# Beginning a feed-forward phase with the last two rows of the attention phase, kept on chip

## The chip, the cores and the metric

One Trainium2 chip, of which the kernel uses one core. The metric is the device time of one execution in microseconds, the median of several runs. The core has five engines that run their own instruction streams and meet at semaphores: TensorE (PE, with its weight loads shown as PEld), VectorE (DVE), ScalarE (ACT), GpSimd (POOL) and SyncE (SP), which here issues every transfer. TensorE's granted clock has two levels in these traces, 2.4 GHz (PEclk 1.00) and 1.2 GHz (PEclk 0.50).

## What is computed

32 rows (B) of 256 positions (S) with 512 channels (D), all float32. First gated cross-attention with 16 heads of 32 channels, rotary embedding on q and k, a causal and a padding mask; then a gated feed-forward layer with integer weights, 1536 hidden channels:

```python
x = x + tanh(g_xattn[0]) * attention(layernorm(x), ctx, ctx, mask, Wq, Wk, Wv, Wo, bo)
x = x + tanh(g_ffn[0]) * ffn(layernorm(x), w_gate, w_up, w_down)

def ffn(x, w_gate, w_up, w_down):          # weights are int32, times 1/127
    gate, up = x @ wg.T, x @ wu.T
    return (silu(gate) * up) @ wd.T
```

## The kernel before

Two phases, one after the other, each a block with an instruction stream per engine. At the end of a block all engines meet at a barrier; all on-chip memory of the first phase is given back, and the second phase's tiles are laid into it. The order of work on every engine is written out by hand.

**Precision.** TensorE multiplies in a rounded format, so each operand is split in two: a rounded part (`..._hi`, mostly by ScalarE) and the rest (`..._lo`, by a subtraction on VectorE or GpSimd), and two or three products are added up.

**Attention phase** (`attention_phase`). `each_batch(body)` goes over the rows; within a row each engine's `body(b)` has 16 steps `s`, one for each head. The work of several rows is interleaved: in row b's steps PE also projects q, v and k of rows b+1 and b+2, turns x of row b+2 (`transpose_x`), and multiplies row b-1's attention output by Wo (`project_along("o", ...)`, line 722, steps 8 to 11). VectorE then adds the residual (`add_residual`, line 613, steps 11 and 12) into `x_res`, which has two buffers, one for even and one for odd rows. SP stores each finished row to `x2_dram` (`store_x2`, line 284). After the last row comes one more `body(Batch(B))`, in which only row B-1's remainder is left: the last two heads' transposes, the last `products`, the output's scaling, rounding and splitting (`scale_out`, `round_out`, `split_out`), the projection and the residual. A head's chain is: `score` on PE, `mask_scores` on VectorE (line 578), `exponentials` on ScalarE (line 408), `transpose_probs` on PE (line 767), a copy by ScalarE or, for every fourth head, by VectorE (`copy_probt`, lines 423 and 589). At the end SP waits until every store has landed (line 308).

SP's order in row b is: the second halves of the stacked k and q (`stack_half`, many small transfers from one place on chip to another), the residual's load (`load_residual`), the next row's stacks and loads, the store of row b-1, the load of ctx.

**Feed-forward phase** (`ffn_phase`). SP loads two constants (lines 897 and 898), then x2's row 0 (`load`, line 910), three weight tiles of 768 KB into `w_stage` (`load_weights`, line 904), x2's row 1, and the other nine weight tiles, each as soon as the stage it takes is free. The 12 hidden tiles are taken in turn, k = 0 to 11. In the first row each weight tile is made ready on the way: ScalarE rounds it (`round_weights`, line 970), VectorE splits it (`split_weights`, line 1010), ScalarE sums the squares of the rest (`check_weights`, line 975; the sums decide whether the later rows need the third product). PE's `gate_up(b, k)` is 24 matmuls in the first row and 16 later (line 1138), `down(b, k)` six and four (line 1150). Between them lie tanh (line 961), silu and the hidden product. The statistics, normalising, transposes (line 1163) and splits of row b+1 are done in the middle of row b; for row 0 they stand ahead of everything, so PE's stream begins with eight transposes. ScalarE's order at the opening is: gate's tanh (line 949), tile 0's rounding, the rounding of x, tile 1's rounding, the check of tile 0, then the loop with tile 2's rounding behind the first tanh.

Of the kernel before, what the change touches and what calls it, by code (L numbers as in the profile page):

```python
# [74 lines left out]
def attention_phase(nc, x, ctx_t, mask, g_xattn, wq_t, wk_t, wv_t, wo_t, bo, cos, sin, causal, ident, x2_dram):  # L75
# [4 lines left out]
    with ExitStack() as ctx:  # L80
# [6 lines left out]
        def sem(name):  # L87
# [11 lines left out]
        x_raw = sb("x_raw", [P, TT, D])  # L99
        x_res = sb("x_res", [P, 2, TT, D])  # L100
        xnt_hi = sb("xnt_hi", [P, KT, S], F32R)
        xnt_lo = sb("xnt_lo", [P, KT, S], F32R)
        ctx_raw = sb("ctx_raw", [P, KT, S])
# [8 lines left out]
        rope_sum = sb("rope_sum", [P, 2, 2, S])  # L112
        rope_sin = sb("rope_sin", [P, 2, 2, S])
# [19 lines left out]
                   probt[:, :, :].rearrange("p n k -> p (n k)")[:, 0:KT * D].rearrange("p (k n) -> p k n", k=KT)]  # L133

# [93 lines left out]
        def _(sp):  # L228
# [52 lines left out]
            def store_x2(b):  # L281
                if b.exists:
                    sp.wait_ge(x2_ready, b.count(TT, TT))
                    sp.dma_start(x2_dram[b.row], x_res[:, b.c, :, :]).then_inc(x2_stored[b.c], 16)

            def body(b):
                stack_half("k", b, 1)
                stack_half("q", b, 1)
                load_residual(b)
                stack_half("k", b + 1, 0)  # L290
                load_x(b + 3)
                stack_half("q", b + 1, 0)
                load_mask(b + 2)
                store_x2(b + -1)
                load_ctx(b + 3)
# [11 lines left out]
            for c in range(2):  # L307
                sp.wait_ge(x2_stored[c], 16 * B // 2)

        @block.gpsimd  # L310
        def _(pool):
# [73 lines left out]
            each_batch(body)  # L385
            body(Batch(B))

        @block.scalar
        def _(act):
# [80 lines left out]
            def body(b):  # L470
                for s in range(H):
# [12 lines left out]
                    if s in (12, 14):  # L484
                        round_out(b, (s - 12) // 2)

# [10 lines left out]
        def _(dve):  # L497
# [117 lines left out]

            def body(b):
                for s in range(H):
                    mask_scores(b, s)
# [25 lines left out]
                    if s == 13:  # L644
                        variance(b + 3)
                    if s == 15:
# [19 lines left out]
        def _(pe):  # L666
# [73 lines left out]

            def score(b, h):
# [50 lines left out]
            def body(b):  # L792
                for s in range(H):
                    score(*b.head(s + 1))
                    transpose_probs(*b.head(s - 2))
                    if s % HG == HG - 1:
                        products(*b.group(s // HG - 1))
                    if s < 4:
# [17 lines left out]
def ffn_phase(nc, x2_dram, g_ffn, w_ffn, ident, out_dram):  # L816
    with ExitStack() as ctx:  # L817
# [16 lines left out]
        xt_hi = sb("ffn_xt_hi", [P, 2, KT, S], F32R)  # L834
        xt_lo = sb("ffn_xt_lo", [P, 2, KT, S], F32R)
# [21 lines left out]
        def turned(b, u):  # L857

            return down_ps[1][0] if b.is_first and u else tr_ps

# [3 lines left out]
        w_loaded = [sem(f"w_loaded{n}") for n in range(3)]  # L864
# [9 lines left out]
        stats_ready = sem("ffn_stats_ready")  # L874
        moments_ready = sem("ffn_moments_ready")
        var_ready = sem("ffn_var_ready")
        rstd_ready = sem("ffn_rstd_ready")
        xn_ready = sem("ffn_xn_ready")
        x_transposed = sem("ffn_x_transposed")
        x_rounded = sem("ffn_x_rounded")  # L880
        x_split = sem("ffn_x_split")
# [10 lines left out]

        block = ctx.enter_context(nc.Block())

        @block.sync
        def _(sp):
# [3 lines left out]
            def load_weights(k):  # L900
                if k >= 3:

                    sp.wait_ge(w_checked, k - 2)
                sp.dma_start(w_stage[:, k % 3, :, :].bitcast(I32), w_ffn[:, k, :, :]).then_inc(w_loaded[k % 3], 16)

            def load(b):
                if b.exists:

                    sp.wait_ge(y_stored, (b + -1).count(16, 0))
                    sp.dma_start(x2[:, b.c, :, :], x2_dram[b.row]).then_inc(x2_loaded[b.c], 16)  # L910

            def store(b):
                sp.wait_ge(y_ready, b.count(TT, TT))
                sp.dma_start(out_dram[b.row], x2[:, b.c, :, :]).then_inc(y_stored, 16)

            load(Batch(0))
            for k in range(3):
                load_weights(k)
            load(Batch(1))
# [13 lines left out]
        def _(pool):  # L933
# [9 lines left out]
            inverse_std(Batch(0))  # L943
# [3 lines left out]
        def _(act):  # L947
            act.wait_ge(consts_loaded, 32)
            nc.scalar.activation(gate[:, :], gate[:, :], ACT.Tanh).then_inc(gate_ready, 1)

            def round_x(b, u):
                if b.exists:
                    act.wait_ge(x_transposed, b.count(2, u + 1))
                    nc.scalar.activation(xt_hi[:, b.c, 2 * u:2 * u + 2, :], turned(b, u)[:, :].rearrange("p (k s) -> p k s", k=2),
# [47 lines left out]
        def _(dve):  # L1002
            dve.wait_ge(gate_ready, 1)

            nc.vector.tensor_scalar(gate[:, :], gate[:, :], DEQ, None, ALU.mult).then_inc(gate_scaled, 1)
# [7 lines left out]
            def statistics(b):  # L1013
                if b.exists:
                    dve.wait_ge(x2_loaded[b.c], b.half_count(16))
# [27 lines left out]
            def split_x(b, u):  # L1043
                if b.exists:
                    dve.wait_ge(x_rounded, b.count(2, u + 1))
                    nc.vector.tensor_tensor(xt_lo[:, b.c, 2 * u:2 * u + 2, :], turned(b, u)[:, :].rearrange("p (k s) -> p k s", k=2),  # L1046
                                            xt_hi[:, b.c, 2 * u:2 * u + 2, :].bitcast(F32), ALU.subtract).then_inc(x_split, 1)
# [25 lines left out]
            first = Batch(0)  # L1073
            statistics(first)
            statistics_there(first)
            aggregate(first)
            variance(first)
            for t in range(TT):
                normalise(first, t)
            split_weights(0)  # L1080
            split_x(first, 0)
            split_x(first, 1)
            split_weights(1)
# [169 lines left out]
```

## Time and profile before

| | |
|---|---|
| median of 3 runs | 2413.91 us (2413.74 to 2414.47) |
| the profiled execution's own time | 2415.12 us |
| its span, first to last instruction | 2413.3 us |
| PE busy | 2331.2 us, 97% |
| DVE, ACT, POOL busy | 60%, 48%, 35% |
| mean granted clock of TensorE | 0.989 of 2.4 GHz |
| attention phase, to the barrier | 0 to 1249.9 us |
| feed-forward phase | 1249.9 us to the end |

Times in the trace are us from the start of the span. The end of one execution lies a little outside its span (2415.12 against 2413.3). An engine's busy share is an average over the two phases; what matters here is the stretch in which one gives way to the other. A row of the timeline may merge several instructions (x4); its bracket gives the idle time of the engine ahead of it and what ended that. In the chain of waits each piece is what the next one waited for, and "issue" is time for which the profile shows no cause.

### The profile page before, as it was taken

To read this page: it belongs to the slowest core of one execution; us is meant where nothing else is said; L and a number is where in the kernel's file an instruction comes from. 1 tells how busy PE (TensorE), PEld (TensorE's weight loads), DVE (VectorE), ACT (ScalarE), POOL (GpSimd) and SP (SyncE) were. 2 spreads that over 40 slices of the span, in tenths; PEclk is the share of its full clock that TensorE was granted. 3 is DMA by queue.
4 is the path that set the end of the run, shared out by engine and by line. 5 is a ranking of instruction groups with operands and counts; after the bars stand their busy time and mean duration, and the time that the engine had idled before them with its cause. 6 is when DMAs were issued, how large, how long until landed. Compare 5 with 4: busy or idle time off the path is not lost. (4 is left out here: it accounts for less than half of the span.)

```text
span 2413.3 us, 51274 instructions
## 1 busy us (share of the span) xinstructions
PE 2331.2 (97%) x17786; PEld 2098.7 (87%) x17786; DVE 1448.3 (60%) x4629; ACT 1159.4 (48%) x3819; POOL 851.0 (35%) x838
## 2 busy tenths in 40 slices
PE   4999999999999999999968999999999999999999
PEld 4888888888888888888748999999999999999998
DVE  3667767776776666666635555555555555555554
ACT  2666666666676676666746222222222222222222
POOL 5766767767667667677410000000000000000000
PEclk9999999999999999999969999999999999999999
DMA  5887788888888888887833000000000000000100
GB/s 158 146 155 146 140 156 141 146 156 142 149 152 142 151 149 138 156 140 146 126 97 111 36 36 27 27 36 36 18 36 36 34 20 36 36 27 27 36 36 18
DMA packets 97411, 223.52 MB, mean 93 GB/s; under 512 B 16512, under 2 KB 21120, under 8 KB 96640
## 3 DMA queue, kind: packets, MB, share of 16 engines
q1 hardware_dynamic: 97152, 220.20, 45.8%
q8 instruction: 146, 2.39, 0.5%
q14 instruction: 113, 0.93, 0.2%
HBM read 85.92 MB, written 33.55 MB: 50 GB/s over the span
## 5 line engine op out<-in xcount | busy, mean ns | idle before, releaser
L961 ACT ACTIVATE th<-gu_ps 128x256 f32<-128x256 f32 x384 | 147.8, 385 | 772.5 <-PE gu_ps L1138 772.5
L1138 PE MATMUL gu_ps<-ffn_xt_hi,ffn_hi 128*128 128x256 f32 x3072 | 499.5, 284 | 7.6 <-issue 5.3
L1138 PE MATMUL gu_ps<-ffn_xt_lo,ffn_hi 128*128 128x256 f32 x3072 | 492.9, 283 | 0.0
L1138 PEld LDWEIGHTS gu_ps<-ffn_xt_hi,ffn_hi 128*128 128x128 f32 x3072 | 443.6, 190 | 37.9 <-issue 8.3
L1052 DVE SCALAR_TENSOR_TENSOR silu<-th,gu_ps 128x256 f32<-128x256 f32 x384 | 161.7, 421 | 499.3 <-ACT th L961 499.2
L408 ACT ACTIVATE prob<-prob,neg_max 128x128 f32<-128x128 f32 (+1 forms) x1024 | 452.2, 445 | 18.7 <-DVE neg_max L578 18.4
L1138 PEld LDWEIGHTS gu_ps<-ffn_xt_lo,ffn_hi 128*128 128x128 f32 x3072 | 423.4, 191 | 0.0
L941 POOL TENSOR_TENSOR ffn_rstd<-ffn_var_eps,ffn_minus_half 128x2 f32<-128x2 f32 x32 | 22.1, 690 | 1088.8 <-DVE ffn_var_eps L1034 1088.8
L423 ACT ACTIVATE probt<-probt_ps 128x384 f32<-128x384 f32 x384 | 188.5, 491 | 350.7 <-PE probt_ps L767 348.5
L578 DVE CUSTOM_DVE_ANT_0 prob<-score_ps,mask_sb 128x128 f32<-128x128 f32 (+1 forms) x1024 | 319.2, 348 | 16.9 <-PE score_ps L752 15.9
L1150 PE MATMUL down_ps<-ffn_hi,hid_lo 128*128 128x512 f32 x768 | 304.2, 396 | 0.0
L1150 PE MATMUL down_ps<-ffn_hi,hid_hi 128*128 128x512 f32 x768 | 302.2, 393 | 0.4 <-DVE hid_lo L1065 0.4
L767 PE MATMUL probt_ps<-identity,prob 128*128 128x128 f32 x1536 | 263.8, 281 | 9.4 <-ACT probt L423 6.1
L408 ACT ACTIVATION_READ_ACCUMULATOR prob<-prob,neg_max 128x1 f32 x1024 | 194.1, 190 | 0.0
L362 POOL TENSOR_TENSOR ot_lo<-out_sb,ot_hi 128x256 fp32r<-128x256 f32 x128 | 94.3, 737 | 272.9 <-ACT ot_hi L468 272.9
L339 POOL TENSOR_TENSOR rope_sum<-rope_sum,rope_sin 128x256 f32<-128x256 f32 x256 | 183.7, 738 | 1.0 <-DVE rope_sin L530 1.0
L589 DVE COPY probt<-probt_ps 128x384 f32<-128x384 f32 x128 | 71.4, 558 | 171.6 <-PE probt_ps L767 171.6
L767 PEld LDWEIGHTS probt_ps<-identity,prob 128*128 128x128 f32 x1536 | 160.8, 142 | 12.1 <-ACT probt L423 8.5
L1065 DVE TENSOR_TENSOR hid_lo<-hid,hid_hi 128x256 fp32r<-128x256 f32 x384 | 162.9, 424 | 2.1 <-PE down_ps L1150 1.2
L699 PE MATMUL proj_ps<-ctx_hi,wk_hi 128*128 128x256 f32 x512 | 155.4, 303 | 6.5 <-POOL ctx_lo L320 4.9
L1150 PEld LDWEIGHTS down_ps<-ffn_hi,hid_hi 128*128 128x128 f32 x768 | 145.9, 190 | 17.1 <-DVE hid_lo L1065 0.9
L1150 PEld LDWEIGHTS down_ps<-ffn_hi,hid_lo 128*128 128x128 f32 x768 | 144.0, 188 | 17.8
(106 smaller groups left out, 5114.0 us busy)
## 6 DMA issues: line engine op xcount, KB each, us to landing
k_stack<-kt_hi SPq DMA_DIRECT2D x256, 128.0 KB, 4.5
q_stack<-qt_hi SPq DMA_DIRECT2D x256, 128.0 KB, 6.0
ctx_raw<-in_ctx_t SPq DMA_DIRECT2D x32, 512.0 KB, 5.2
x_raw<-in_x SPq DMA_DIRECT2D x32, 512.0 KB, 6.7
k_stack<-kt_lo SPq DMA_DIRECT2D x128, 128.0 KB, 4.6
q_stack<-qt_lo SPq DMA_DIRECT2D x128, 128.0 KB, 6.7
x_res<-in_x SPq DMA_DIRECT2D x32, 512.0 KB, 7.0
x_scratch<-x_res SPq DMA_DIRECT2D x32, 512.0 KB, 3.1
```

What stands on the lines that cost most here:

```text
L339: last = nc.gpsimd.tensor_tensor(rope_sum[:, u, odd, :], rope_sum[:, u, odd, :], rope_sin[:, u, 1 - odd, :], ALU.add)
L362: nc.gpsimd.tensor_tensor(ot_lo[:, g, :], out_sb[:, g % 2, :], ot_hi[:, g, :].bitcast(F32), ALU.subtract).then_inc(out_split, 1)
L408: last = nc.scalar.activation(prob[:, h % 4, lo:hi], prob[:, h % 4, lo:hi], ACT.Exp, bias=neg_max[:, h % 4, t:t + 1], scale=-1.0, accum_ou ...
L423: nc.scalar.activation(probt[:, h % 8, :], probt_ps[:, 0:3 * P], ACT.Copy).then_inc(probt_copied_act, 1)
L578: last = nc.vector.tensor_tensor_reduce(out=prob[:, n, lo:hi], in0=score_ps[h % 2][:, lo:hi], in1=mask_sb[:, b.c, lo:hi], scale=-SCALE, sc ...
L699: last = nc.tensor.matmul(bank_of(name, b, u)[:, tile * S:(tile + 1) * S], wt[:, k, cols], mv[:, k, :], start=(i == 0), stop=(i == len(ste ...
L767: last = nc.tensor.transpose(probt_ps[:, k * P:(k + 1) * P], prob[:, h % 4, k * P:(k + 1) * P], identity[:, :])
L961: nc.scalar.activation(th[:, k % 2, :], gu_ps[k % 3][:, 0:S], ACT.Tanh, scale=0.5 * DEQ).then_inc(tanh_done, 1)
L1052: nc.vector.scalar_tensor_tensor(silu2[:, k % 2, :], th[:, k % 2, :], 1.0, gu_ps[k % 3][:, 0:S], ALU.add, ALU.mult).then_inc(silu_done, 1)
L1065: nc.vector.tensor_tensor(hid_lo[:, k % 3, :], hid[:, k % 2, :], hid_hi[:, k % 3, :].bitcast(F32), ALU.subtract).then_inc(hid_split, 1)
L1138: last = nc.tensor.matmul(gu_ps[k % 3][:, w * S:(w + 1) * S], weights[:, k, w, i * P:(i + 1) * P], xt[:, b.c, i, :], start=(n == 0), stop= ...
L1150: last = nc.tensor.matmul(down_ps[b.c][t][:, :], hid_part[:, k % 3, t * P:(t + 1) * P], weights[:, k, WD, :], start=(k == 0 and n == 0), s ...
```

## The change

The feed-forward phase takes the rows in the order B-2, B-1, 0, 1, ... (`row_of`). The last two rows of attention are neither stored nor loaded: `x_res` outlives the first phase and is the second one's `x2`. A new class `Passage` holds what outlives the barrier: `x_res`, the turned and split x (`xt_hi`, `xt_lo`), `w_stage` and some semaphores. To make room, attention's `x_raw`, `ctx_raw`, `rope_sum` and `rope_sin` are laid into `w_stage`.

Inside attention, row B-2 is made ready: its statistics on VectorE in step 13 of the last row, the inverse root on GpSimd ahead of the closing body, and in the closing body the normalising on VectorE (step 2), eight transposes on PE (step 4, behind the last `products`) into the two score banks, two roundings on ScalarE (step 6) and two splits on VectorE (step 7). SP issues the first three weight loads in the last row, behind that row's residual load.

In the feed-forward phase the opening's load, statistics, transposes and splits go, as do the first three weight loads. ScalarE's order becomes: tile 0's rounding, tile 1's, gate's tanh, the check of tile 0.

```diff
             def store_x2(b):
-                if b.exists:
+                if b.exists and b.row < B - 2:
...
+            def load_ffn_weights(k):
+                sp.wait_ge(x_transposed, 2 * B)
+                sp.wait_ge(ctx_split, B)
+                sp.wait_ge(rope_split["q"], 2 * B)
+                sp.dma_start(passage.w_stage[:, k, :, :].bitcast(I32), w_ffn[:, k, :, :]).then_inc(passage.w_loaded[k], 16)
...
                 load_residual(b)
+                if b.row == B - 1:
+                    for k in range(3):
+                        load_ffn_weights(k)
...
             for c in range(2):
-                sp.wait_ge(x2_stored[c], 16 * B // 2)
+                sp.wait_ge(x2_stored[c], 16 * (B // 2 - 1))
...
             each_batch(body)
+            pool.wait_ge(passage.var_ready, 1)
+            nc.gpsimd.tensor_tensor(rstd[:, :], var_eps[:, :], minus_half[:, :], ALU.pow).then_inc(passage.rstd_ready, 1)
             body(Batch(B))
...
+                    if b.row == B and s == 6:
+                        for u in range(2):
+                            round_opening_x(u)
...
+            def opening_statistics():
+                c = (B - 2) % 2
+                dve.wait_ge(xn_ready, TT * B)
+                dve.wait_ge(x2_ready, TT * (B - 1))
+                for t in range(TT):
+                    last = nc.vector.bn_stats(stats[:, t, :], x_res[:, c, t, :])
+                last.then_inc(passage.stats_ready, 1)
+                dve.wait_ge(passage.stats_ready, 1)
+                for t in range(TT):
+                    last = nc.vector.bn_aggr(moments[:, t, :], stats[:, t, :])
...
+            def normalise_opening():
+                dve.wait_ge(pv_done, HG * (B - 1))
+                dve.wait_ge(passage.rstd_ready, 1)
...
                     if s == 13:
                         variance(b + 3)
+                        if b.row == B - 1:
+                            opening_statistics()
...
+            def transpose_opening_x(u):
+                pe.wait_ge(passage.xn_ready, TT)
+                pe.wait_ge(masked, H * B)
+                for k in range(2):
+                    for t in range(TT):
+                        at = (k * TT + t) * P
+                        last = nc.tensor.transpose(score_ps[u][:, at:at + P], xn_opening[:, t, (2 * u + k) * P:(2 * u + k + 1) * P],
+                                                   identity[:, :])
...
+                    if b.row == B and s == 4:
+                        for u in range(2):
+                            transpose_opening_x(u)
...
-        w_stage = sb("w_stage", [P, 3, 3, D])
-        x2 = sb("x2", [P, 2, TT, D])
+        w_stage, x2 = passage.w_stage, passage.x_res
...
-            load(Batch(0))
-            for k in range(3):
-                load_weights(k)
-            load(Batch(1))
             for k in range(3, HT):
                 load_weights(k)
...
             round_weights(0)
-            for u in range(2):
-                round_x(Batch(0), u)
             round_weights(1)
+            act.wait_ge(consts_loaded, 32)
+            nc.scalar.activation(gate[:, :], gate[:, :], ACT.Tanh).then_inc(gate_ready, 1)
             check_weights(0)
...
-            pe.wait_ge(consts_loaded, 32)
-            for u in range(2):
-                transpose(Batch(0), u)
```

## Rows read from the trace of the kernel before

**Rows 1.** The page: the chain that ended last, by engine.

```profile
PE 47%; DVE 0%; issue 0%; DMA 0%; ACT 0%; SPq 0%; POOL 0%; DVEq 0%; ACTq 0%; POOLq 0%
```

**Rows 2.** The chain in order of time, 1150 to 1300 us: start, us, what.

```profile
1249.91 0.07 issue
...
1250.83 4.28 DMA x<-x_scratch
...
1262.41 5.06 PE gu_ps L1138 x24
...
1271.25 3.10 PE gu_ps L1138 x24
```

**Rows 3.** Timeline, end of attention: start, us, engine, line, what, count, [idle before].

```profile
1237.83 0.77 PE L722 MATMUL proj_ps<-wo_hi,ot_hi 128*128 128x512 f32 x1 [2.42 <-issue]
...
1246.10 0.75 DVE L613 SCALAR_TENSOR_TENSOR x_res<-proj_ps,gate,x_res 128x512 f32<-128x512 f32 x1 [2.06 <-PE proj_ps L722]
1246.88 0.33 SPq L284 DMA_DIRECT2D x_scratch<-x_res  x1
```

**Rows 4.** The view of line 308, SP's last wait in attention.

```profile
L308 SPq EVENT_SEMAPHORE  x1: 17/17/17, 1249.5 to 1249.5; - x1
```

**Rows 5.** Timeline, opening of the feed-forward phase.

```profile
1250.35 0.43 SPq L898 DMA_DIRECT2D ffn_gate<-in_g_ffn  x1
...
1253.35 0.20 ACT L949 ACTIVATE ffn_gate<-ffn_gate 128x1 f32<-128x1 f32 x1 [16.42 <-DMA ffn_gate<-in_g_ffn]
...
1255.13 1.29 DVE L1017 BATCH_NORM_STATS2 ffn_stats<-x 128x6 f32<-128x512 f32 x2 [1.38 <-DMA x<-x_scratch]
...
1256.73 0.17 DVE L1034 TENSOR_SCALAR ffn_var_eps<-ffn_moments 128x2 f32<-128x2 f32 x1
...
1257.11 1.48 ACT L970 ACTIVATE ffn_hi<-w_stage 128x1536 fp32r<-128x1536 int32 x1 [3.55 <-DMA w_stage<-in_w_ffn]
...
1258.82 1.75 DVE L1010 TENSOR_TENSOR ffn_lo<-w_stage,ffn_hi 128x1536 fp32r<-128x1536 int32 x1
...
1259.01 1.09 PE L1163 MATMUL ffn_tr_ps<-ffn_identity,ffn_xn 128*128 128x128 f32 x4 [13.02 <-DVE ffn_xn L1040]
...
1261.62 0.69 DVE L1046 TENSOR_TENSOR ffn_xt_lo<-down_ps,ffn_xt_hi 128x512 fp32r<-128x512 f32 x1 [0.16 <-ACT ffn_xt_hi L954]
...
1264.44 10.10 SPq L904 DMA_DIRECT2D w_stage<-in_w_ffn  x3
```

**Rows 6.** Windows: stretch, length, busy time of each engine, PEclk, DMA share, GB/s.

```profile
1237.80:1242.60 4.80, 4.77 (x11) 3.84 (x12) 0.00 (x0) 0.00 (x0) 2.25 (x1) 0.50 0.00 0
...
1259.00:1262.40 3.40, 1.94 (x8) 1.57 (x9) 2.96 (x3) 2.01 (x3) 0.00 (x0) 0.50 0.71 292
1262.40:1266.60 4.20, 4.19 (x19) 4.20 (x20) 1.76 (x1) 2.02 (x3) 0.00 (x0) 0.50 0.29 76
...
1320.80:1324.40 3.60, 3.51 (x16) 3.54 (x17) 0.00 (x0) 0.00 (x0) 0.00 (x0) 0.50 0.02 5
```

**Rows 7.** Timeline, last row's attention, around VectorE's mask of head 14.

```profile
1225.70 0.24 DVE L578 CUSTOM_DVE_ANT_0 prob<-score_ps,mask_sb 128x128 f32<-128x128 f32 x1
...
1226.21 0.08 DVE L578 DVE_READ_ACCUMULATOR2_ANT neg_max<- 128x1 f32 x1
...
1227.63 0.56 DVE L589 COPY probt<-probt_ps 128x384 f32<-128x384 f32 x1 [1.34 <-PE probt_ps L767]
...
1228.00 0.40 ACT L408 ACTIVATE prob<-prob,neg_max 128x128 f32<-128x128 f32 x1
```

**Rows 8.** Transfers, 1195 to 1215 us: rate in 40 equal slices, and x_res's landing.

```profile
GB/s 0 0 352 410 287 197 221 172 127 131 131 127 131 119 123 111 131 115 131 127 131 127 139 102 143 127 123 152 139 147 147 295 336 8 0 0 0 0 16 33
...
x_res<-in_x SPq DMA_DIRECT2D x1, 512.0 KB, 8.1
```

**Rows 9.** Transfer queues, first 1236 to 1262 us, then 1315.6 to 1321 us.

```profile
q1 hardware_dynamic: 1152, 4.00, 41.4%
...
q8 instruction: 1, 0.02, 1.0%
```

More of the change, by code:

```diff
@@ L72, in each_batch, with __init__, sb, sem @@
         body(Batch(row))
-def attention_phase(nc, x, ctx_t, mask, g_xattn, wq_t, wk_t, wv_t, wo_t, bo, cos, sin, causal, ident, x2_dram):
+class Passage:
+    def __init__(self, nc, ctx):
+        def sb(name, shape, dt=F32):
+            return ctx.enter_context(nc.sbuf_tensor(name, shape, dt))
+        def sem(name):
+            return ctx.enter_context(nc.semaphore(name))
+        self.x_res = sb("x_res", [P, 2, TT, D])
+        self.xt_hi = sb("xnt_hi", [P, KT, S], F32R)
+        self.xt_lo = sb("xnt_lo", [P, KT, S], F32R)
+        self.w_stage = sb("w_stage", [P, 3, 3, D])
+        self.w_loaded = [sem(f"w_loaded{n}") for n in range(3)]
+        self.stats_ready = sem("ffn_stats_ready")
+        self.moments_ready = sem("ffn_moments_ready")
+        self.var_ready = sem("ffn_var_ready")
+        self.rstd_ready = sem("ffn_rstd_ready")
+        self.xn_ready = sem("ffn_xn_ready")
+        self.x_transposed = sem("ffn_x_transposed")
+        self.x_rounded = sem("ffn_x_rounded")
+        self.x_split = sem("ffn_x_split")
+def attention_phase(nc, x, ctx_t, mask, g_xattn, wq_t, wk_t, wv_t, wo_t, bo, cos, sin, causal, ident, w_ffn, x2_dram, passage):
     with ExitStack() as ctx:
@@ L797, in body @@
                         products(*b.group(s // HG - 1))
+                    if b.row == B and s == 4:
+                        for u in range(2):
+                            transpose_opening_x(u)
                     if s < 4:
@@ L863, in ffn_phase @@
         gate_scaled = sem("ffn_gate_scaled")
-        w_loaded = [sem(f"w_loaded{n}") for n in range(3)]
+        w_loaded = passage.w_loaded
         w_rounded = sem("w_rounded")
@@ L1071, in output @@
                                                ALU.mult, ALU.add).then_inc(y_ready, 1)
[L1073 to L1079, printed above, removed]
             split_weights(0)
-            split_x(first, 0)
-            split_x(first, 1)
             split_weights(1)
+            dve.wait_ge(gate_ready, 1)
+            nc.vector.tensor_scalar(gate[:, :], gate[:, :], DEQ, None, ALU.mult).then_inc(gate_scaled, 1)
             dve.wait_ge(gate_scaled, 1)
@@ L1155, in transpose @@
                 if b.exists:
+                    if b.row == 1:
+                        pe.wait_ge(consts_loaded, 32)
                     pe.wait_ge(xn_ready, b.count(TT, TT))
[L1159 removed]
+                    pe.wait_ge(x_split, b.count(2, u))
                     for k in range(2):
```

94 lines of the change are left out of this document (55 added, 39 removed).

## The prediction

> **What bounds the kernel now.** I read the page first, then the chain of waits in order of time around the change of phase, then the timeline of the same stretch, then windows for TensorE's clock. The page's chain goes back through the feed-forward matmuls only: 47% of the span is PE, and of other engines the chain holds almost nothing [rows 1]. So the feed-forward phase is one unbroken run of TensorE, and whatever its first matmuls lose or gain moves the end by the same amount. The chain in order shows where that run starts: at the phase barrier (1249.91), through the load of x2's row 0 from DRAM (4.28 us), to the first gate-and-up group at 1262.41; the third group starts at 1271.25, and from there on PE never waits in the first row [rows 2]. Between the last attention matmul, which releases VectorE's last residual at 1246.10, and 1262.41 stand 16 us of one serial chain [rows 2, 3]: residual add to 1246.85, store of x2, its landing (SP's last wait ends at 1249.5) [rows 4], barrier, load, statistics, inverse root on GpSimd, normalising, transposes, rounding and splitting [rows 5].
>
> **What the change removes.** The store of the last row and its landing: 1246.85 to 1249.5, 2.65 us. The load, statistics, normalisation, transposes and splits of the first row after the barrier. These go from 1249.91 to 1262.41, 12.5 us, but something takes their place.
>
> **What stays after the barrier.** The rounded weights lie in memory that attention still uses, so only their raw tiles are early. ScalarE rounds tile 0 (1.48 us), VectorE splits it (1.75 us), and PE's first group waits for that split [rows 5]. With two handovers of about 0.15 us in all (split of x ends at 1262.31, PE starts at 1262.41 [rows 2, 5]) this is 3.4 us. Tile 1 is split 1.8 us after tile 0, and the group that needs it comes only after group 0, which is longer: hidden, by some 3 us. The gate's tanh now stands behind the rounding of tiles 0 and 1; its constant comes 3.0 us after its issue (1250.35 to 1253.35 [rows 5], the issue being SP's second after the barrier), so ScalarE may wait some 0.4 us there, ahead of the check of tile 0, behind which the load of tile 3 is queued. In the kernel before that load left at 1264.44, 6.8 us ahead of the third group [rows 2, 5]; by my sum it leaves near 1252.0, 6.7 us ahead of it. The same lead, so no cost.
>
> **Group 0.** It took 5.06 us because the clock was at half until about 1266.6: 19 matmuls in 4.2 us at 0.50 [rows 2, 6]. In the kernel after PE has been idle for 4 to 5 us when it starts. The nearest row is the pause after the first row, also of 5 us, behind which PE ran at 0.50 for 3.6 us, 16 matmuls [rows 6]. Sixteen at that pace, one more in part, seven at the full pace (half the time each) make 4.7 us. Ends: 2.9 us (full clock throughout) and 5.1 (half throughout). I take 4.7. Then group 2 follows as it does now: tanh, rounding and split of tile 2, 3.78 us from the end of group 0 (1267.47) to 1271.25 [rows 2].
>
> **What is added to the last row of attention.** Four pieces.
>
> VectorE: statistics of row B-2 in step 13 of the last row, 1255.13 to 1256.90, 1.8 us [rows 5]. VectorE comes to them at about 1225.8, ahead of the mask of head 14 (1225.70 to 1226.29, its last piece) and of the copy of head 12's transposed probabilities at 1227.63 [rows 7]. They end at about 1227.6; the mask then ends at 1228.2, where ScalarE's exponential of that head started at 1228.00; the copy ends near 1228.7 instead of 1228.19, and PE's next transposes wait for it. So 0.5 us of the 1.8 reaches the chain of the last heads. Ends: 0 and 1.8. I take 0.5.
>
> The inverse root on GpSimd, the normalising on VectorE, two roundings on ScalarE and two splits on VectorE all fall between 1230 and 1243, where VectorE's next residual, at the end, waits for the projection; GpSimd's and ScalarE's work for the last head group keeps its place, as each piece stands behind it in program order or before it starts. At the opening the same pieces take 3.5 us of the chain (1256.90 to 1259.01, and 1260.95 to 1262.31 [rows 5, 6]), which is their price without that cover; I count nothing.
>
> PE: eight transposes behind the last products. The eight at the opening took 1.94 us at half clock, 1259.01 to 1260.95 [rows 5, 6]. PE sits idle for 2.42 us ahead of the projection at 1237.83 [rows 3], waiting for GpSimd's last split. They fit, with some 0.4 us to spare. They may pay: the projection ran its first 11 matmuls at 0.50, 4.77 us [rows 6], and with the hole filled the clock may come back sooner. Counting 3.6 to 4.2 us of half clock (the two stretches of rows 6 after the phase and after the first row) from the start of the transposes, the projection is slow for 1.2 to 1.8 us instead of 4.8, which saves 1.5; counting from its own start it saves 0.4. Ends: 0 and 2.2 (never slow). I take 1.0.
>
> SP: three weight loads of 768 KB behind the residual's load; behind them on the queue stood only the stores of the last two rows, which go. They stand behind the last stack transfers and x_res on the same queue. In that stretch the stacks move at about 130 GB/s until some 1210.5, and x_res, issued long before that, comes only then, at about 300 [rows 8]. So transfers are served in order there, and the weights' 2.36 MB follow at that pace in 8 us, landed by about 1221; I count nothing. Ends: 0, and what the rival below gives.
>
> **The sum**, in the profiled execution's time. Last residual ends 1246.85; +0.5 -1.0 makes 1246.35. Barrier 0.4 (1249.5 to 1249.91) and first instruction 0.07: 1246.8. Rounding and splitting 3.4: PE starts at 1250.2. Group 0, 4.7: 1254.9. To group 2, 3.8: 1258.7. It was 1271.25: 12.5 us sooner. The rest of the feed-forward phase follows unchanged in length, since PE sets it. That execution took 2415.12 us with a span of 2413.3, 1.2 us over the median of the runs. So 2402.6 for its like, and 2413.91 - 12.5 = 2401.4 for the median.
>
> **The rivals.**
>
> A late last row: the statistics come through in full (1.8 instead of 0.5) and the clock gives nothing. 2.3 us less gain: 2403.7. For it: heads 13 to 15 hang together in a chain over PE, VectorE and ScalarE. Against it: the copy of head 12 had VectorE idle for 1.34 us before it [rows 7]. 0.10.
>
> Code loading at the change of phase. The branch behind the first row costs 5 us, with one packet of instructions in the stretch; around the phase change, 1236 to 1262, the queues show none, only data [rows 9]. If VectorE's code came as late as there, its first split would start at 1246.35 + 5.1 = 1251.4 instead of 1248.4: 3.0 us less, 2404.4. The Trainium skill, page "Runtime: NRT & Kernel Launch", section "Instruction fetch mechanics", says that a taken branch to a target outside the pages held waits for a fetch by DMA; before, 9 us of waiting would have covered one on PE, now little does. By that rule the time is the 2404.4 of this rival if the boundary is such a branch. The empty instruction queue speaks against it. 0.06.
>
> The other side: the weights push into the stacks' transfers. If the last stack transfers share the queue evenly with 2.36 MB that move at x_res's 300 GB/s, they land 7.9 us late and heads 8 to 15 wait as long: gain 4.6, 2409.3. If the weights crawl at the stacks' own 130 GB/s, 18 us: 2419, slower. The turning point is a delay of 12.5 us. Against it: x_res waited its turn [rows 8]. 0.05, of which 0.03 slower.
>
> It does nothing: the barrier still ends as late as before, by another wait of SP's or GpSimd's that the landing now hides, or the first group waits for something I have not seen. 2413 to 2414. SP's other waits were over long before. 0.03.
>
> **The numbers.** The forecast with its own range, 2397.6 to 2404.1 (all its terms at one end or the other: 16.3 or 9.8 us), has 0.74; the rest of 0.02 is unknown. The range of 2398.5 to 2405.5 takes in the first two rivals and leaves out the far corner of the gains. Faster by over 0.2% (4.8 us, about what a measurement of this kernel can tell from no change): 0.74 + 0.10 + 0.06 and a little of the third rival, 0.91; within it 0.06; slower 0.03.
>
> **What would show it.** Right: the chain's feed-forward part starts with ScalarE's rounding of tile 0 within 0.5 us of VectorE's last residual; PE's first gate-and-up 3.4 us later; group 2 3.8 us behind the end of group 0, as now; eight transposes in the hole ahead of the last projection, and that projection's slow part shorter. Wrong: stack transfers landing later than now; a hole of 1 us or more ahead of head 14's exponential; an idle stretch behind the barrier that nothing releases; group 3 waiting for tile 3.

## The result and the profile after

The kernel with the change took 2405.03 us, median of 7 runs (2402.79 to 2407.06 but for one disturbed run of 8924 us, left out of the comparison); the kernel before, run beside it, 2414.25 us. The ratio is 0.9963 (95% interval 0.9951 to 0.9974): 9 us faster (6.3 to 11.8 by the interval), where 12.5 were forecast. The median lies 3.6 us above the 2401.4 of the forecast: inside the stated range of 2398.5 to 2405.5, by 0.5 us, and outside the sum's own bounds of 2397.6 to 2404.1.

The chain of the changed kernel has the shape that was forecast. First the profiled execution of the result (2402.79 us, the fastest of its seven); columns: start, us, what.

```profile
1246.74 1.49 ACT ffn_hi L1062
...
1248.25 1.77 DVE ffn_lo L1099
...
1250.16 5.07 PE gu_ps L1221 x24
...
1259.01 3.11 PE gu_ps L1221 x24
```

The load, statistics and transposes of [rows 2, 5] are gone: the chain of this phase starts with ScalarE's rounding, and the third group starts at 1259.01 instead of 1271.25. The span ended 12.3 us sooner (2413.3 to 2401.0). That looks like the forecast met to a few tenths. It was not, as the timeline of the attention phase's end shows (same execution; a bracket is idle time ahead of the engine's instruction).

```profile
1207.09 0.58 SPq L277 DMA_DIRECT2D x_res<-in_x  x1
...
1229.20 1.23 DVE L674 BATCH_NORM_STATS2 stats<-x_res 128x6 f32<-128x512 f32 x2
...
1230.76 0.17 DVE L681 TENSOR_SCALAR var_eps<-moments 128x2 f32<-128x2 f32 x1
1230.88 0.29 DVE L629 CUSTOM_DVE_ANT_0 prob<-score_ps,mask_sb 128x128 f32<-128x128 f32 x1
...
1237.14 1.04 PE L836 MATMUL score_ps<-identity,v_sb 128*128 128x128 f32 x8
...
1239.72 0.47 PE L809 MATMUL proj_ps<-wo_hi,ot_hi 128*128 128x512 f32 x1 [1.55 <-issue]
...
1245.68 0.75 DVE L664 SCALAR_TENSOR_TENSOR x_res<-proj_ps,gate,x_res 128x512 f32<-128x512 f32 x1 [2.06 <-PE proj_ps L809]
1246.72 0.10 POOL L1030 MEMSET ffn_minus_half<- 128x2 f32 x1 [4.75 <-POOLq L106]
```

The last row's residual load, which stands at a fixed place in SP's order, leaves 3.05 us later than in the kernel before, whose timeline has

```profile
1204.04 0.59 SPq L250 DMA_DIRECT2D x_res<-in_x  x1
```

In three more executions with these attention rows it leaves later still (1207.43 below; 1208.18 and 1208.59 in the experiments x_late and weights_late). Attention's rows became longer, which no step of the prediction held. And the last projection ran at the full clock from its first matmul (0.47 us; 0.77 in [rows 3]), so that the last residual ended at 1246.43 all the same. A loss of 3 us and a gain of nearly 4 cancel.

The same kernel run again (2407.5 us both in the profiled run and as the median of 7; ratio 0.9962, 0.9949 to 0.9974) shows the loss without the gain. Its timeline, the same places, and its chain:

```profile
1207.43 0.58 SPq L277 DMA_DIRECT2D x_res<-in_x  x1
...
1239.09 1.92 PE L836 MATMUL score_ps<-identity,v_sb 128*128 128x128 f32 x8
...
1241.71 0.77 PE L809 MATMUL proj_ps<-wo_hi,ot_hi 128*128 128x512 f32 x1 [0.71 <-issue]
...
1249.63 0.75 DVE L664 SCALAR_TENSOR_TENSOR x_res<-proj_ps,gate,x_res 128x512 f32<-128x512 f32 x1 [2.05 <-PE proj_ps L809]
```

```profile
1250.69 1.49 ACT ffn_hi L1062
...
1254.11 5.47 PE gu_ps L1221 x24
...
1263.37 3.11 PE gu_ps L1221 x24
```

Here the third group comes 7.9 us sooner than in [rows 2]. From it to the end of the span the three executions take 1142.1, 1142.0 and 1142.3 us (end less start of the third group): the phase behind is unchanged, as forecast.

### The profile page after: what moved, and what is told of

The parts are those of the page before. It is cut to its first block and busy times, and to the rows that moved or that the text cites. A ratio compares the mean times of both kernels' runs of the same rounds, so it can differ in the third digit from the quotient of the medians.

```text
span 2401.0 us, 51274 instructions
## 1 busy us (share of the span) xinstructions
PE 2329.5 (97%) x17786; PEld 2099.0 (87%) x17786; DVE 1447.8 (60%) x4629; ACT 1159.5 (48%) x3819; POOL 851.9 (35%) x838
## 5 line engine op out<-in xcount | busy, mean ns | idle before, releaser
L1221 PE MATMUL gu_ps<-xnt_hi,ffn_hi 128*128 128x256 f32 x1536 | 249.9, 284 | 5.5 <-DVE ffn_lo L1099 5.5
L1221 PE MATMUL gu_ps<-ffn_xt_hi,ffn_hi 128*128 128x256 f32 x1536 | 249.7, 284 | 5.1 <-issue 5.1
L1221 PE MATMUL gu_ps<-xnt_lo,ffn_hi 128*128 128x256 f32 x1536 | 246.5, 283 | 0.0
L1221 PE MATMUL gu_ps<-ffn_xt_lo,ffn_hi 128*128 128x256 f32 x1536 | 246.4, 283 | 0.0
L1221 PEld LDWEIGHTS gu_ps<-xnt_hi,ffn_hi 128*128 128x128 f32 x1536 | 221.7, 190 | 20.7 <-issue 6.1
L1221 PEld LDWEIGHTS gu_ps<-ffn_xt_hi,ffn_hi 128*128 128x128 f32 x1536 | 222.0, 190 | 20.3 <-issue 5.2
L1221 PEld LDWEIGHTS gu_ps<-xnt_lo,ffn_hi 128*128 128x128 f32 x1536 | 211.8, 191 | 0.0
L1221 PEld LDWEIGHTS gu_ps<-ffn_xt_lo,ffn_hi 128*128 128x128 f32 x1536 | 211.7, 191 | 0.0
L377 POOL TENSOR_TENSOR w_stage<-w_stage 128x256 f32<-128x256 f32 x256 | 184.1, 740 | 1.0 <-DVE w_stage L581 1.0
```

The costliest lines, as they stand in the source:

```text
L377: last = nc.gpsimd.tensor_tensor(rope_sum[:, u, odd, :], rope_sum[:, u, odd, :], rope_sin[:, u, 1 - odd, :], ALU.add)
L1221: last = nc.tensor.matmul(gu_ps[k % 3][:, w * S:(w + 1) * S], weights[:, k, w, i * P:(i + 1) * P], xt[b.c][:, i, :], start=(n == 0), stop= ...
```

## The experiments

All were timed in five rounds beside the kernel before. Ratios are to that kernel.

**The changed kernel once more (again).** No edit.

> The changed kernel once more, on the chip of the next three, as their measure. Two theories are at stake. A, the place of xnt: in the profile of the changed kernel the q projection takes 2 ns more per matmul than before (283 against 280 ns for one, 1.52 against 1.50 us for twelve), 48 matmuls a row, 3 us over the phase; the carried tiles moved xnt_hi and xnt_lo to byte addresses that are 0 modulo 64, like the weights', where they stood at 32 modulo 64 before. B, chance: the 3 us by which attention's rows are late are scatter of an execution, and so is the clock in attention's last row. Expected of this run: A: about 9 us under the kernel before, and the rows again late by 0.1 us each (a twelve of q projection 1.52 us). B: anywhere from 8 to 13 us under, the twelve at 1.50 us. Both: the first gate-and-up group 3.4 us behind ScalarE's first rounding, the stretch of half clock in the last row at another place than in the first profile.

Measured: 2407.5 us against 2414.89, 7.4 us under it. Both profiled executions have the slower q projection that theory A names (6.06 us a row where the kernel before has 5.99; how this is counted stands under the next experiment). Windows on both executions of the changed kernel show what differs (columns as in [rows 6]). First that of the result, then the second.

```profile
1225.00:1232.00 7.00, 4.75 (x41) 3.45 (x39) 5.20 (x23) 5.24 (x21) 0.73 (x1) 1.00 0.00 0
1232.50:1239.70 7.20, 4.22 (x51) 2.84 (x51) 2.23 (x8) 5.02 (x16) 2.94 (x5) 1.00 0.00 0
1239.70:1245.60 5.90, 5.85 (x24) 4.43 (x24) 1.68 (x3) 0.09 (x1) 2.27 (x1) 1.00 0.01 3
```

```profile
1225.00:1232.00 7.00, 4.71 (x41) 3.55 (x37) 5.20 (x24) 5.53 (x21) 0.73 (x1) 1.00 0.00 0
1232.20:1241.70 9.50, 7.43 (x52) 4.71 (x51) 2.25 (x8) 5.28 (x16) 2.94 (x5) 0.51 0.01 2
1241.70:1246.00 4.30, 4.29 (x10) 3.43 (x11) 0.92 (x2) 0.09 (x1) 2.25 (x1) 0.50 0.00 0
```

TensorE's work from 1225 to 1232 is alike in both (41 matmuls, 4.7 us busy, full clock). Before that, from 1200 to 1225, the mean granted clock is 0.80 in both, but the stretches at half clock lie at different times: one of them from 1213.6 to 1220.4 in the first execution, and from 1215.3 to 1218.7 in the second. Behind 1232 one execution keeps 1.00 through the products, the transposes and the projection, and the other falls to 0.50 for all of them until 1246. The code is the same, so the transposes in the hole do not decide it; the part up to the last residual is 3.6 us shorter in the first (from VectorE's last reciprocal, 11.6 us against 15.2). Of the profiled executions of the kernels that do all of the change's work early, three ran this tail at the full clock and four at half; of the other six, five ran it at half and one (before_d64) in part.

**The q projection's operand moved by 32 bytes (q_apart).** Below, the operand that PEld loads is called stationary (here the weights), the one that the matmul streams past it moving (here x), and the distance is the moving tile's address less the stationary one's, by the order and sizes in which the kernel lays its tiles. In the changed kernel the carried tiles are laid first, so that xnt_hi and xnt_lo begin at the same address modulo 256 bytes as the weights; before, they stood at 32. The edit moves them by 32 and all that lies behind them, the weights too, by 64: the distance becomes 224.

```diff
         self.x_res = sb("x_res", [P, 2, TT, D])
+        sb("shift_a", [P, 8])
         self.xt_hi = sb("xnt_hi", [P, KT, S], F32R)
         self.xt_lo = sb("xnt_lo", [P, KT, S], F32R)
+        sb("shift_b", [P, 8])
```

> Only xnt_hi and xnt_lo are moved by 32 bytes (and 32 more are left behind them, so that all other tiles keep their place modulo 64). A: the q projection is as fast as before the change, 1.50 us for twelve, 3 us less than the changed kernel. In the feed-forward phase every second row reads its x from the same tiles, against weights at 0 modulo 64: if the rule is the distance of the two operands modulo 64, the 16 gate-and-up matmuls of these rows' 12 tiles fall from 1.91 us to about 1.88 as well, 16 rows x 12 x 0.03 = 6 us more: 9 us under the changed kernel, 2396. If only attention's projection cares, 2402. B: no difference from the changed kernel.

Measured: 2401.78 us, ratio 0.9945 (0.9932 to 0.9959), 5.7 us under the unshifted kernel beside it (2407.5). Only addresses differ. The sum over a row's q projection (time from each matmul's start to the next one's, mean of rows 5 to 30) is 6.00 us, against 6.06 in both executions of the changed kernel and 5.99 before: 0.05 by 32 rows is 1.7 us. The feed-forward matmuls on the same carried tile gained too, 119.4 to 118.4 ns from one start to the next within a group: 3072 of them, 3.1 us. So the total is the 2402 that was expected if attention alone gained, but the parts are not: attention gained less, and the feed-forward phase half of the 6 us of the other case.

**The feed-forward phase's second tile as well (all_apart).** The edit above, and the same round ffn_xt_hi and ffn_xt_lo (`shift_c`, `shift_d`).

> As the run before, and the other x of the feed-forward phase (ffn_xt_hi, ffn_xt_lo) is moved by 32 bytes too. A with the distance rule: every row's gate-and-up gains 12 x 0.03 us, 12 us over the phase, with attention's 3 us 15 under the changed kernel: 2390. A without it: 2402. B: as the changed kernel.

Measured: 2394.46 us, ratio 0.9912 (0.9897 to 0.9927). That lies between the two expected totals. Steps on the second tile fell from 119.4 to 117.1 ns. 3072 by 2.3 ns is 7.1 us, nearly all of the 7.3 between the two kernels' medians.

**The kernel before with the turned x moved (before_q_like).** 32 unused bytes ahead of xnt_hi and 32 behind xnt_lo, in the kernel before.

> The kernel before, and only xnt_hi and xnt_lo moved by 32 bytes, onto addresses that are 0 modulo 64 as the weights' are. A: the q projection slows to 1.52 us for twelve, 3 us over the kernel before: 2417. B: no difference, 2414.

Measured: 2417.57 us, ratio 1.001 (1.0001 to 1.0019): the time that was expected, but not for the reason given. The q projection, now at 64, became faster (5.94 us a row), and the k projection, whose ctx had moved by 64 bytes as well, slower (6.07 instead of 5.97). Zero against not zero was too simple; the amount of the distance counts.

**The q projection alone at zero (before_q_zero).** The kernel before with 96 bytes ahead and 32 behind, so that ctx moves by 128.

> Edit: the kernel before with 128 bytes of unused columns, 96 ahead of the turned x and 32 behind it, so that in the q projection alone the two operands' addresses differ by 0 modulo 128 as in the changed kernel, instead of 32; every other tile keeps its place modulo 128. No instruction changes. Theory (the carried tiles' place in memory made the q projection slower): the q projection takes 6.04 us a row instead of 5.97, k stays at 5.98, and the attention phase becomes 2 to 3 us longer: about 2416.5 us median. Rival (the 3 us by which the changed kernel's attention rows came later were chance, or came from the tiles laid into the weight stage): q stays at 5.97 a row and the time at 2414.

Measured: 2417.05 us, ratio 1.0009 (1.0000 to 1.0018). Again the total came as expected and the parts did not: q 6.02 us a row, and k, which was to stay as it was, 6.05. So a move by 128 bytes is not neutral; modulo 128 falls. By distances modulo 256, a row's projection takes, in the kernels so far: at 0 6.06 us, at 32 5.97 (k) and 5.99 (q), at 64 5.94, at 96 6.07, at 128 6.02, at 160 6.05, at 224 6.00. That reading was made after the fact, from these kernels' addresses, and was tried below.

**All moving tiles at 64 modulo 128 (d64).** The changed kernel with unused columns ahead of xnt, ctx, k_stack, ffn_xt and th, and behind some of them:

```diff
         self.x_res = sb("x_res", [P, 2, TT, D])
+        sb("shift_a", [P, 16])
...
+        sb("shift_e", [P, 16])
         xt_hi = [passage.xt_hi, sb("ffn_xt_hi", [P, KT, S], F32R)]
```

> Edit: the changed kernel with unused columns between the tiles, so that every moving operand of TensorE (x, ctx, the hidden tile, the attention output, the stacked k, the probabilities) begins at 64 modulo 128 bytes from the stationary operand it meets. No instruction changes. Theory (distance rule: what counts is the distance of the two addresses modulo 128, 0 slowest, then 96, then 32, then 64): gate-and-up steps of 119.1 ns in the changed kernel become about 116.5, some 2.5 us for each thousand, 6144 of them 15 us; down some 3 us; q, k, v and the o-projection 4 to 5 us; about 2383 us median (2380 to 2388). Rival (any distance other than 0 serves alike): as the kernel with all tiles shifted by 32 bytes, 2394 us, with gate-and-up steps of 117.0 ns. Rival (layout does nothing, the earlier differences were chance): 2405 to 2407.

Measured: 2383.02 us, ratio 0.9865 (0.985 to 0.988); run again, 2378.97, ratio 0.9851 (0.9836 to 0.9866). The expected 2383 holds and the rivals' 2394 and 2405 fall. The rule behind the 2383 does not hold: it went by distances modulo 128, which the run above puts out, and by it all gate-and-up steps were to take about 116.5 ns. The carried tile, at 192 modulo 256, takes 116.4, the second one, at 64, 117.4. That the total was met is in part chance.

**Was it the distance modulo 256 (turned_at_192)?** d64 with the second tile 128 bytes further (`shift_e` and `shift_f` of 48 columns instead of 16).

> Edit: d64 with the feed-forward phase's second turned x (ffn_xt_hi and ffn_xt_lo) 128 bytes further, at 192 instead of 64 modulo 256 from the weights; every other tile keeps its place modulo 256. Theory of distances modulo 256 (in d64 the carried x, at 192, takes 116.4 ns a gate-and-up step and ffn_xt, at 64, 117.4): ffn_xt's 3072 steps come down by 1 ns: 3 us faster than d64, 2380. Rival (modulo 128 is all that counts, and the difference between the two has another cause): no change, 2383.

Measured: 2375.92 us against 2378.97 for d64 on the same chip, 3 us less, ratio 0.9843 (0.983 to 0.9857). The medians alone would not carry 3 us, but the windows do. Two stretches of 900 us, one in attention and one in the feed-forward phase, at the full clock, in the kernel before, the changed one run again, d64 and this one; the number to read is PE's count, the first bracket.

```profile
200.00:1100.00 900.00, 893.90 (x7448) 781.51 (x7450) 626.33 (x2372) 619.89 (x2248) 624.99 (x607) 1.00 0.83 148
1400.00:2300.00 900.00, 900.00 (x6390) 841.73 (x6389) 481.40 (x1212) 244.37 (x670) 17.92 (x26) 1.00 0.09 31
```

```profile
200.00:1100.00 900.00, 893.70 (x7432) 781.12 (x7425) 633.71 (x2372) 619.38 (x2243) 624.09 (x607) 1.00 0.83 148
1400.00:2300.00 900.00, 900.00 (x6389) 841.72 (x6388) 481.25 (x1212) 244.58 (x670) 17.95 (x26) 1.00 0.09 30
```

```profile
200.00:1100.00 900.00, 894.05 (x7477) 781.41 (x7477) 631.47 (x2384) 621.50 (x2256) 628.91 (x613) 1.00 0.83 149
1400.00:2300.00 900.00, 900.00 (x6481) 843.26 (x6480) 488.67 (x1229) 248.05 (x680) 18.61 (x27) 1.00 0.09 31
```

```profile
200.00:1100.00 900.00, 893.43 (x7465) 780.11 (x7464) 630.36 (x2383) 621.32 (x2255) 630.39 (x614) 1.00 0.83 149
1400.00:2300.00 900.00, 900.00 (x6513) 844.32 (x6512) 490.50 (x1232) 249.30 (x683) 17.97 (x26) 1.00 0.09 31
```

PE is busy for the whole 900 us of the feed-forward stretch in all four: by busy shares nothing is left to win. But it gets through 6390, 6389, 6481 and 6513 matmuls. The change left this stretch alone (6390, 6389) and slowed attention's a little (7448 to 7432 and, in the first execution, 7417; 0.2 to 0.4%); placing the tiles sped up the feed-forward by 1.4 and then 1.9%. Steps on the moved tile went from 117.4 to 116.2 ns, 3.7 us over 3072 of them, though 64 and 192 are the same modulo 128.

**The kernel before in the same layout (before_d64).** The kernel before with all moving tiles at 64 modulo 128.

> Edit: the kernel before, without the change, laid out as in d64: TensorE's moving tiles begin at 64 modulo 128 bytes from the stationary ones; no instruction differs from the kernel before. Theory (the change's own gain is some 12 us, 3 of which were hidden because the carried x was laid where TensorE is slower): with the tiles placed alike, the change is worth 11 to 12 us: 2394 to 2395 us here against 2383 for d64. Rival (the change is worth 9 us wherever the tiles lie, the attention rows became longer for another reason): 2392.

Measured: 2396.11 us (2391.63 to 2398.96), ratio 0.9925 (0.9911 to 0.9939). Against d64's two medians the change is worth 13 to 17 us here, more than the 11 to 12 expected. 3.4 us of it is layout again: the stretch behind the branch of the first row takes 1080.9 us here and 1077.5 in d64, where half the rows use the carried tile, which stands at 192 modulo 256, while here all stand at 64. The rest, 10 to 14 us, holds the expectation but does not pin it down.

**The weights late (weights_late).** The changed kernel with its three early loads put behind the constants of the second phase.

```diff
-                if b.row == B - 1:
-                    for k in range(3):
-                        load_ffn_weights(k)
...
+            for k in range(3):
+                sp.dma_start(w_stage[:, k, :, :].bitcast(I32), w_ffn[:, k, :, :]).then_inc(w_loaded[k], 16)
```

> Edit: the changed kernel, but the first three weight tiles are loaded by the feed-forward phase behind its two constants, as before; the row's turning and splitting stay early. Theory (the early loads are worth what waits for tile 0): the first load leaves 1 us behind the barrier and lands some 6 us later, so ScalarE's first rounding starts 6 to 7 us later than the 0.3 us it takes in the changed kernel: about 6.5 us slower than the changed kernel, 2411 to 2413. Rival (the weights' early transfer disturbs the stacks of the last row, so that part of its gain is given back in attention): attention gets faster by 1 us or more and the loss is that much smaller.

Measured: 2410.01 us, ratio 0.9978 (0.9969 to 0.9987), 2.5 to 5 us over the changed kernel's two medians and less than the 6.5 expected. The timeline shows the wait that was expected, 6.5 us from the last residual to the first rounding:

```profile
1258.18 1.48 ACT L1061 ACTIVATE ffn_hi<-w_stage 128x1536 fp32r<-128x1536 int32 x1 [15.14 <-DMA w_stage<-in_w_ffn]
...
1261.60 1.19 PE L1220 MATMUL gu_ps<-xnt_hi,ffn_hi 128*128 128x256 f32 x4 [10.76 <-DVE ffn_lo L1098]
```

One microsecond of it came back: behind 10.8 us of idleness group 0 took 4.5 us to its tanh, where it takes 5.2 and 5.6 in the two executions of the changed kernel. The last row of attention, in which the early loads run, did not get faster without them: 27.85 us from the load of x_res to VectorE's last reciprocal, 27.75 in the changed kernel run again, and 15.26 against 15.20 from there to the last residual. The early transfer disturbs nothing that these stretches show.

**The row late (x_late).** The changed kernel with both rows kept on chip and early weights, but row B-2's statistics, normalising, transposes and splitting at the second phase's opening.

```diff
-                        if b.row == B - 1:
-                            opening_statistics()
...
+            first = Batch(0)
+            statistics(first)
...
+                normalise(first, t)
```

> Edit: the changed kernel with early weights and both rows kept on chip, but row B-2's statistics, normalising, transposes, rounding and splitting are done at the opening of the feed-forward phase, as before. Theory: from the opening statistics to the first gate-and-up group took 7.3 us in the kernel before, 1255.13 to 1262.41, against 3.4 us from the first rounding in the changed kernel; and the last row of attention is 0.6 us shorter without the statistics: 3.3 us slower than the changed kernel, 2408 to 2410. Rival (the transposes in the hole ahead of the last projection bring TensorE's clock back sooner): attention's last projection also slows by 1 us or more, 2410 to 2412.

Measured: 2409.72 us, ratio 0.9975 (0.9965 to 0.9984), 2 to 5 us over the changed kernel. From its timeline:

```profile
1250.42 1.48 ACT L1051 ACTIVATE ffn_hi<-w_stage 128x1536 fp32r<-128x1536 int32 x1 [9.90 <-PEq L106]
...
1250.47 1.28 DVE L1098 BATCH_NORM_STATS2 ffn_stats<-x_res 128x6 f32<-128x512 f32 x2
...
1257.74 1.19 PE L1221 MATMUL gu_ps<-xnt_hi,ffn_hi 128*128 128x256 f32 x4 [1.46 <-DVE xnt_lo L1127]
```

7.3 us from the first rounding to the first group, as expected, instead of 3.4. Its last projection began at half clock, for 10 matmuls, like that of the changed kernel run again. Its window, beside the last one above:

```profile
1241.40:1245.80 4.40, 4.38 (x10) 3.50 (x11) 0.00 (x0) 0.00 (x0) 2.23 (x1) 0.50 0.00 0
```

From the first to the last matmul the projection took 7.44 us with the hole ahead of it empty, and 7.42 in the other with the hole filled: with the tail at half clock, the transposes there neither cost nor bring anything.

## Why the prediction came out as it did

**Removed: right.** The store, its landing, the load and the opening's chain are gone, and no other wait took their place. From the last residual's end to ScalarE's first rounding 0.31 us pass in both executions (forecast 0.4 and 0.07).

**Rounding and splitting: right.** 3.42 us to PE's first group (3.4). The gate's tanh found its constant there, and tile 3's load left at 1251.65, 7.4 us ahead of the third group: no cost, as said. 3.78 us from the end of group 0 to group 2, to the digit.

**Statistics: right in size.** From the last residual load to VectorE's last reciprocal the last row took 27.26 us before and 27.75 in the second execution, both with the tail at half clock: 0.5, as taken. (The first execution's 27.72 had the last 2.3 us of it at full clock and is not like them.) Against x_late (26.69) it is 1.1. Either way they delayed the mask of head 14 (1230.88, just behind `var_eps`).

**Hidden work: right.** Normalising, root, rounding, splits and transposes fit: the reciprocal stands 6.54 us ahead of the projection before and in the second execution alike, where the transposes took 1.92 us at half clock (1.94 forecast) and left 0.7 us of the hole.

**Weights: right.** They waited for the stacks. Rates of the changed kernel, 1195 to 1230 us in 40 slices, and the landing of the weights and of x_res (size and us from issue to landing at the end):

```profile
GB/s 115 105 28 0 112 407 208 199 119 129 133 122 129 124 129 122 126 145 117 150 112 365 435 386 421 428 442 389 258 14 7 0 0 0 0 0 0 0 0 0
...
w_stage<-in_w_ffn SPq DMA_DIRECT2D x3, 768.0 KB, 10.7
...
x_res<-in_x SPq DMA_DIRECT2D x1, 512.0 KB, 8.1
```

The stacks' 120 to 150 GB/s last until 1213, as in [rows 8], then 365 to 442 follow; x_res lands in 8.1 us as before. All is there by 1221, 25 us early. The rival of pushing weights is out.

**Group 0: mis-sized.** Forecast 4.7 us; 5.07 and 5.47 measured. Windows of the first execution:

```profile
1250.10:1253.70 3.60, 3.54 (x16) 3.57 (x17) 1.65 (x2) 1.52 (x2) 0.00 (x0) 0.50 0.33 61
1253.70:1255.30 1.60, 1.60 (x12) 1.60 (x12) 0.00 (x0) 0.00 (x0) 0.00 (x0) 0.73 0.86 353
```

At a mean of 0.73, some 0.9 of the last 1.6 us were at half: 4.5 us in all, and in the other execution the whole group, not the 3.6 of the pause behind the first row [rows 6]. The upper end, 5.1 for a group at half clock throughout, was too low by the prediction's own rows: 16 matmuls in 3.6 us make 5.4 for 24, and the 5.06 of the kernel before had its last part at the full clock. So the bound was 0.4 short of the 5.47. (The sum's upper end is off as well: its terms at their best add up to 16.0 us, not 16.3.)

**The clock of the last projection: the step's reason failed.** Taken as -1.0 because the transposes would bring the clock back sooner. Measured from the last reciprocal to the last residual's end: 11.62 and 15.20 us against 15.55 before, so 3.9 us or 0.3, with the same instructions, and 0.3 also without the transposes (x_late, 15.23). The 3.9 lie beyond the step's upper end of 2.2, because the work ahead of the projection got faster too. The tail is at the full or the half clock from the products of heads 8 to 11 on, 5 us ahead of the transposes. What decides between the two was not found; they are apart already between 1200 and 1225. Nor is it excluded that the early work makes the full clock likelier, which three of seven executions kept throughout and none of the other six: they are too few to tell.

**The step that was missing: "the rest unchanged" for attention.** The prediction followed every moved instruction and not the moved addresses. `Passage` lays x_res and the turned x ahead of the weights; with that the q projection's operand went from 32 to 0 modulo 256 and its row from 5.99 to 6.06 us. One of its three products, in the kernel before and in the changed one (durations min/median/max in ns, first and last start):

```profile
L699 PEld LDWEIGHTS proj_ps<-xnt_lo,wq_hi x512: 187/188/192, 35.3 to 1176.2; 128*128 128x128 f32 x171
L699 PE MATMUL proj_ps<-xnt_lo,wq_hi x512: 277/280/282, 35.4 to 1176.3; 128*128 128x256 f32 x171
```

```profile
L786 PEld LDWEIGHTS proj_ps<-xnt_lo,wq_hi x512: 187/192/192, 35.8 to 1179.2; 128*128 128x128 f32 x171
L786 PE MATMUL proj_ps<-xnt_lo,wq_hi x512: 274/283/283, 35.9 to 1179.3; 128*128 128x256 f32 x171
```

The slower row is 2.1 us over 32 rows, of the 3.05 and 3.4 by which attention's last row came later; the rest is within what single executions of one layout scatter by (attention's q projections, first to last, took 1139.5 and 1142.7 us in q_apart and all_apart, which are the same in attention). As this scatter is as large as the whole delay, the 2.1 us rest on the rows of the projection, alike to 0.001 us in four executions, and not on the phase's length.

Together for the second execution, which lies at the median of its own runs: 12.5 forecast, less 3.4 (rows), 0.7 (clock), 0.8 (group 0), plus 0.2 (barrier), makes 7.8, where the third group came 7.9 us sooner. What the change removes and what takes its place came as forecast; "the rest unchanged" did not hold for attention, and the reason given for the clock did not either. The number was met in the first profile by chance: its clock gave back nearly what the rows had lost.

**The rivals.** A late last row: no, 0.5. Code loading: no. All engines but PE, which waits for its operand, are at work within 0.4 us of the last residual; in the stretch of 1236 to 1251 us there is one instruction packet, and nothing waits for it. At the branch behind the first row PE still sits idle for 5.1 us. The rule of the Trainium skill (page "Runtime: NRT & Kernel Launch", section "Instruction fetch mechanics") speaks of a taken branch whose target lies outside the pages held. The trace shows no such wait at the change of phase.

## What to carry to other kernels

When a phase is limited by one engine, work moved from its opening into the end of the phase ahead is worth what the opening's chain held, as long as each moved piece finds a hole; here 3.9 us of the row and some 5 of the weights. A change of what lives where is a change of addresses: write down where each operand of the limiting engine stands before and after, since here the addresses alone were worth 30 us, three times what the change brought. Compare counts of matmuls in windows of equal length before believing that a busy engine is at its limit, and profile a kernel twice before believing that a step met its forecast.

## What the hardware showed

**A matmul's price depends on where its two operands lie.** Same shapes, types, counts and clock; only unused columns between tiles. The rows of the feed-forward matmuls on the second tile (`ffn_xt_lo`) in the changed kernel and in d64, durations min/median/max in ns, with their first and last start:

```profile
L1221 PEld LDWEIGHTS gu_ps<-ffn_xt_lo,ffn_hi x1536: 187/192/330, 1309.3 to 2391.7; 128*128 128x128 f32 x192
L1221 PE MATMUL gu_ps<-ffn_xt_lo,ffn_hi x1536: 280/282/415, 1309.5 to 2391.8; 128*128 128x256 f32 x192
```

```profile
L1229 PEld LDWEIGHTS gu_ps<-ffn_xt_lo,ffn_hi x1536: 187/188/330, 1305.5 to 2373.0; 128*128 128x128 f32 x192
L1229 PE MATMUL gu_ps<-ffn_xt_lo,ffn_hi x1536: 276/279/415, 1305.8 to 2373.1; 128*128 128x256 f32 x192
```

The weight load and the matmul that runs beside it both get shorter, 192 to 188 and 282 to 279 ns, and the stretch from first to last start by 15 us (1082.3 to 1067.3). From start to start within a group, a gate-and-up step takes 119.4 ns at a distance of 0 bytes modulo 256, 117.1 at 32, 117.4 at 64, 116.2 to 116.4 at 192 and 118.2 to 118.4 at 224. It is the distance that orders these, not the moving tile's own address: that is 64 modulo 256 for the x that takes 117.4 in before_d64 and for the carried x that takes 116.4 in d64. But the distance is not all. At 64 a row's q projection takes 5.94 us in before_q_like and 5.89 in before_d64, although x and the weights lie at the very same addresses in both; other tiles' places differ. The Trainium skill, page "TensorE: Matmul & The Clock Gate", section "Step-by-step: what each phase is for", says that the two operands have read ports of their own, so that loading the next tile's weights takes no read bandwidth from the running matmul. That gives no reason for the distance to matter; the measurement says that it does, by up to 3 ns of 119. What in the memory makes it so, what else counts, and whether the period is 256 bytes or more, no run here shows.

**The best version.** The changed kernel with its tiles placed (turned_at_192) takes 2375.92 us, 38 us or 1.6% under the kernel before; the change itself, in the layout it came with, is 9 of them.
